# Another order inside layer 1's attention loop: masks, scatters and the normalised x at other places in the batch

## The chip, the cores and the metric

The kernel runs on one core of one Trainium2 chip. The metric is device time in microseconds for one execution of the whole kernel. Five engines work side by side and meet only through semaphores: TensorE (PE, with its weight loads as PEld), VectorE (DVE), ScalarE (ACT), GpSimd (POOL) and SyncE (SP), which here only issues DMA transfers. Each engine runs its own program strictly in the order in which it is written.

## What is computed

The reference runs two transformer layers over x of shape (16, 256, 256): 16 batches of 256 rows. Each layer is a cross-attention onto a context of 77 rows per batch, followed by a feed-forward network in which one of 8 experts is chosen for each row.

```python
x = x + tanh(g_xattn[0]) * L0_xattn(layernorm(x), ctx, ...)
x = x + tanh(g_ffn[0])   * L0_ffn(layernorm(x), ...)        # 8 experts, hidden size 1024
x = x + tanh(g_xattn[1]) * L1_xattn(layernorm(x), ctx, ctx, mask, ...)
x = x + tanh(g_ffn[1])   * L1_ffn(layernorm(x), ...)        # 8 experts, hidden size 256
# L1_xattn, 8 heads of 32:
scores = einsum(q, k) / sqrt(32) + mask * -1e9              # mask (16, 256, 77)
out = einsum(softmax(scores), v)
# L1_ffn: expert = argmax(x @ Wg + bg), y = gelu(x @ W1[e] + b1[e]) @ W2[e] + b2[e]
```

## The kernel before

Each layer has three stretches: a preamble, a loop over the 16 batches (the attention, and at its heels the choice of experts), and a loop over 39 tiles of 128 rows that have been sorted by expert. The change touches layer 1's attention loop and what stands right ahead of it and behind it. Every engine has its own version of that loop, written out by hand for each batch b; the order of the calls in it is the order of the work on that engine. `U` is 2 in layer 1: a batch has two units u of 128 rows, all heads together.

What the parts do, by engine, with the lines that the profile shows:

- **TensorE**, `batch1`: `turn_p` transposes the softmax of a unit (L997), `scores` makes the scores of the next batch (L984), `turn_rows` transposes the normalised rows of batch b-2 for the routing (L1057), `weigh_v` multiplies by v (L1023), `turn_x` transposes the normalised x of batch b+2 (L909), `project_q` makes its queries (L928), `route` makes the routing logits and the ranks within an expert (L1069, L1076, L1079).
- **VectorE**, `batch1` (not edited): `softmax_unit(b + 1, 0)` adds the mask to the scores (L1313), takes the row maximum (L1317) and subtracts it (L1318); `normalise(b, 0)` divides by the softmax's sum and adds to the residual rows (L1326, L1331, L1337); `row_stats(b - 1)` takes mean and variance of the finished rows (L1360, L1363); then `softmax_unit(b + 1, 1)`, `prep_stats(b + 3)` for the layernorm ahead of the attention (L1274, L1277), `normalise(b, 1)` and `choose(b - 2)`, which picks the expert and writes the slots of batch b-3 (L1382 to L1415; the slots are L1409).
- **ScalarE**, `batch1`: `pt_evac` copies the transposed softmax out of PSUM (L698), `rT_evac` the transposed rows (L728), `xT_evac` the transposed x (L672), `q_evac` the queries (L683); `exp_unit` is the exponential (L690), `x_apply` normalises x (L705), `row_apply` normalises the finished rows (L713).
- **POOL**: `scale_mask` multiplies a raw mask by -1e9 (L565) into one of two buffers, `make_kbd` (L571) and `build_v` (L590) lay out keys and values, `rstd_rows` (L540 to L547) and `rstd_batch` (L528 to L534) make the reciprocal standard deviations, `scatter(k)` writes the two tiles of batch k to the sorted rows in DRAM with two indirect DMAs (L553), once their slots are known.
- **SP** issues, per batch: `load_v` (L337), `load_mask` (L313), `load_batch` three batches ahead (L306) and two pieces of expert weights (L390).

The raw mask has one buffer: `load_mask(b)` waits until `scale_mask(b - 1)` has read it. The scaled masks have two; `scale_mask(b)` waits until the scores of batch b-2 are done with. One PSUM bank (7) serves `turn_x`, `project_q` and `turn_rows` in turn, and their semaphores keep that order. `rstd_batch(b + 1)` waits for `x_apply(b)`, `x_apply(b)` for `turn_x(b - 1)`, `route(b - 2)` for `normalise(b, 0)`, and `weigh_v(b, 1)` for the same.

Of the kernel before, what the change touches and what calls it, by code (L numbers as in the profile page):

```python
# [29 lines left out]
NB, S, D, Z = 16, 256, 256, 77  # L30
# [92 lines left out]
def flamingo_kernel(nc, x, ctx_in, mask, g_xattn, g_ffn,  # L123
                    w_q0, b_q0, w_kv0, b_kv0, w_o0, b_o0, w1_0, b1_0, w2_0, b2_0, wr0, br0,
                    w_q1, b_q1, w_k1, b_k1, w_v1, b_v1, wr1, br1, w1_1, b1_1, w2_1, b2_1, out):
    with ExitStack() as ctx:
# [162 lines left out]
        def _(sp):  # L289
# [131 lines left out]
            for L in (0, 1):  # L421
                if L == 0:
                    load_ctx(0, 0)
                    load_batch(0, 0, with_ctx=False)
                    load_consts(0)
                    load_biases(0)
                    sp.wait_ge(zeros_made, 1)
                    for n, slots in ((0, slice(0, 2)), (1, slice(0, 8)), (1, slice(8, NB))):
                        count, d = slots.stop - slots.start, D // ATT[n]["H"]
                        sp.dma_start(v_dram[n][slots, VROWS[n]:VROWS[n] + VPADS, :].rearrange("s r d -> r s d"),  # L430
                                     pad_rows[0:VPADS, 0:count * d].rearrange("r (s d) -> r s d", d=d)).then_inc(v_padded, 16)
                    for b in range(1, NB + 1):
                        if b < NB:
                            load_batch(0, b)
                        store_v(0, b - 1)
                        load_v(0, b - 1)
                        if b == NB - 1:
                            sp.wait_ge(bias_split, 1)
                        load_weights(0, b - 1)
                else:  # L440
                    sp.wait_ge(F["y_sb", 0], SLOT_TILES)
                    load_biases(1)
                    rows_back(sp, 0)
                    for b in range(3):
                        load_batch(1, b, with_ctx=False)
                    for b in range(NB):
                        store_v(1, b)
                        if b == 1:
                            load_v(1, 0)
                            load_mask(0)  # L450
                    sp.wait_ge(bias_split, 2)
                    for b in range(NB):
                        if b > 0:
                            load_v(1, b)
                            load_mask(b)
                        if b + 3 < NB:
                            load_batch(1, b + 3, with_ctx=False)
                        load_weights(1, b)
                if L == 0:
                    sp.wait_ge(A["av_ps", 0], ATT[0]["units"] * NB)  # L460
                    sp.dma_start(w2sb[:, VB0:E * 8, :], w2_0.rearrange("e (c p) n -> (e c) p n", p=P)[VB0:E * 8, :, :].rearrange("a p n -> p a n")
                                 ).then_inc(weights_loaded[L], 16)
                experts_io(L)
# [5 lines left out]
        def _(pool):  # L469
# [52 lines left out]
            for L in (0, 1):  # L522
# [72 lines left out]
                if L == 0:  # L595
                    pool.wait_ge(const_chain, c[0])
                    rstd_batch(0)
                    frame_v()
                    build_v(0)
                    pool.wait_ge(tanh_done, 1)  # L600
                    pool.tensor_scalar(gated_bo[:], gated_bo[:], tg[:, 0:1], None, ALU.mult).then_inc(tgb_done, 1)
                    pool.wait_ge(tgb_done, 1)
                    rstd_batch(1)


                    for b in range(NB):
                        if b > 0:
                            add_bias(b - 1, 1)
                        if b < NB - 1:
                            build_v(b + 1)  # L610
                        if b > 0:
                            rstd_rows(b - 1)
                        if b > 2:
                            scatter(b - 3)
                        if b < NB - 2:
                            rstd_batch(b + 2)
                        add_bias(b, 0)
                    add_bias(NB - 1, 1)
                else:
                    pool.wait_ge(F["y_sb", 0], SLOT_TILES)  # L620
                    frame_v()
                    make_kbd(0)
                    rstd_batch(0)
                    make_kbd(1)
                    scale_mask(0)
                    rstd_batch(1)
                    build_v(0)
                    rstd_batch(2)
                    for b in range(NB):
                        if b + 1 < NB:  # L630
                            scale_mask(b + 1)
                        if b + 2 < NB:
                            make_kbd(b + 2)
                        if b + 1 < NB:
                            build_v(b + 1)
                        if b > 0:
                            rstd_rows(b - 1)
                        if b + 3 < NB:
                            rstd_batch(b + 3)
                        if b > 2:  # L640
                            scatter(b - 3)


                rstd_rows(NB - 1)
                for k in range(NB - 3, NB):
                    scatter(k)

                def scatter_tile(i, r, m):
# [11 lines left out]
        def _(act):  # L660

            for L in (0, 1):
# [91 lines left out]
                else:  # L754
# [15 lines left out]
                            exp_unit(0, 0)  # L770
                            q_evac(1)
                    exp_unit(0, 1)
                    x_apply(2)

                def batch0(b):
                    if b > 1:
# [26 lines left out]
                def batch1(b):  # L803
                    pt_evac(b, 0)
                    if b > 1:
                        rT_evac(b - 2)
                    if b < NB - 2:
                        xT_evac(b + 2)
                    if b < NB - 1:
                        exp_unit(b + 1, 0)  # L810
                    pt_evac(b, 1)
                    if b < NB - 2:
                        q_evac(b + 2)
                    if b > 0:
                        row_apply(b - 1)
                    if b < NB - 1:
                        exp_unit(b + 1, 1)
                    if b < NB - 3:
                        x_apply(b + 3)

                for b in range(NB):
                    (batch0 if L == 0 else batch1)(b)
# [66 lines left out]
        def _(pe):  # L889
            pe.wait_ge(const_made, 2)  # L890
            for L in (0, 1):
# [264 lines left out]
                def batch1(b):  # L1156
                    turn_p(b, 0)
                    if b < NB - 1:
                        scores(b + 1, 0)
                    if b > 1:  # L1160
                        turn_rows(b - 2)
                    weigh_v(b, 0)
                    if b < NB - 2:
                        turn_x(b + 2)
                    turn_p(b, 1)
                    if b < NB - 1:
                        scores(b + 1, 1)
                    if b < NB - 2:
                        project_q(b + 2)
                    if b > 1:  # L1170
                        route(b - 2)
                    weigh_v(b, 1)

                for b in range(NB):
# [424 lines left out]
```

## Time and profile before

| | |
|---|---|
| three runs | 1039.52, 1040.68, 1044.71 us, median 1040.68 |
| profiled execution | 1041.39 us, of which the profile's span is 1039.6 us |
| PE busy | 895.3 us, 86% of the span |
| PEld busy | 772.8 us, 74% |
| DVE busy | 529.9 us, 51% |
| ACT busy | 493.3 us, 47% |
| POOL busy | 358.1 us, 34% |

The engine shares are means over the whole kernel. The two loops over expert tiles have TensorE busy nearly all the time; layer 1's attention loop, with what leads into it and out of it, lies between about 655 and 925 us of the span. In rows of the timeline the columns are start in us, duration in us, engine, line, operation, output<-input, shape, count, and in brackets the engine's idle time ahead of it with what ended that. An operation is named by its line. The granted clock is a share of TensorE's 2.4 GHz; 0.50 is 1.2 GHz.

### The profile page before, as it was taken

What the parts mean: (1) busy time and instruction counts of PE and PEld (TensorE: products, weight loads), DVE (VectorE), ACT (ScalarE), POOL (GpSimd) and SP (SyncE); (2) the same over time, 40 slices, a digit from 0 to 9 for tenths busy, and PEclk for the clock granted to TensorE, in tenths of its full rate; (3) what the DMA queues carried; (4) which work ended last, traced back from release to release, by engine and by line L of the source; (5) the groups of instructions that cost most, each with busy time, mean ns of one, the idle gap of its engine ahead of it and who ended that gap; (6) DMA issues with size and microseconds to landing.
All of it is one profiled execution on the core that took longest, in us unless ns stands there. A gap on an engine that the chain in (4) does not pass through costs nothing.

```text
span 1039.6 us, 21110 instructions
## 1 busy us (share of the span) xinstructions
PE 895.3 (86%) x6104; PEld 772.8 (74%) x6105; DVE 529.9 (51%) x1536; ACT 493.3 (47%) x1224; POOL 358.1 (34%) x608
## 2 busy tenths in 40 slices
PE   3799999999998299999999999787877778649995
PEld 2677787787776299999999999676766677537773
DVE  1667877877876412222222221247877777633331
ACT  1355555555554144444444444344545444326663
POOL 5233544444443301111111111314565555513432
PEclk9999999999999599999999999998988888759998
DMA  4432432432311341111011110232222222033330
GB/s 113 131 109 64 101 109 73 113 99 73 85 38 54 116 119 32 37 31 40 28 41 33 33 34 6 56 74 60 71 66 74 70 59 54 32 102 100 108 94 30
DMA packets 120471, 71.84 MB, mean 69 GB/s; under 512 B 76749, under 2 KB 114246, under 8 KB 120399
## 3 DMA queue, kind: packets, MB, share of 16 engines
q1 hardware_dynamic: 111519, 52.05, 19.7%
q0 software_dynamic: 6816, 16.92, 4.6%
q10 hardware_dynamic: 2064, 2.00, 0.6%
q8 instruction: 34, 0.56, 0.2%
q14 instruction: 38, 0.31, 0.1%
HBM read 48.39 MB, written 24.38 MB: 70 GB/s over the span
## 4 chain that ended last, share of the span: by engine, by line
PE 64%; DVE 12%; issue 10%; POOL 6%; ACT 3%; DMA 2%; SPq 1%; ACTq 1%; POOLq 0%; DVEq 0%
PE ps L1210 17%; PE ps L1221 16%; PE ps L1015 6%; PE ps L984 4%; PE ps L928 3%; DVE scratch L1317 3%; PE ps L1044 3%; DVE scratch L1313 2%; PE ps L997 2%; POOL slot_rows L553 2%; PE ps L1069 2%; PE ps L940 2%; PE ps L1196 2%; PE ps L943 1%; DVE scratch L1274 1%
## 5 line engine op out<-in xcount | busy, mean ns | idle before, releaser
L1210 PEld LDWEIGHTS ps<-scratch 128*128 128x128 f32 x1560 | 186.3, 194 | 18.7 <-issue 10.6
L1210 PE MATMUL ps<-scratch 128*128 128x128 f32 x1560 | 192.0, 279 | 6.0 <-ACT scratch L860 5.9
L1221 PE MATMUL ps<-w2sb,scratch 128*128 x780 | 184.5, 384 | 0.5 <-ACT scratch L868 0.5
L868 ACT ACTIVATE scratch<-ps,b1T 128x128 f32<-128x128 f32 x390 | 109.0, 378 | 115.5 <-PE ps L1221 114.2
L1221 PEld LDWEIGHTS ps<-w2sb,scratch 128*128 128x128 f32 x780 | 142.1, 190 | 21.8 <-issue 1.5
L652 POOL DMA_INDIRECT x_between_layers<-scratch,token_i x39 | 38.4, 984 | 264.8 <-DVE scratch L1554 258.1
L1546 DVE TENSOR_SCALAR scratch<-scratch 128x256 f32<-128x256 f32 x78 | 32.9, 422 | 168.0 <-PE ps L1196 157.0
L848 ACT ACTIVATE scratch<-w1sb 128x256 f32 (+1 forms) x117 | 69.5, 625 | 88.3 <-PE ps L1210 69.5
L690 ACT ACTIVATE scratch<-scratch 128x616 f32<-128x616 f32 x96 | 68.7, 715 | 56.2 <-DVE scratch L1318 54.1
L1023 PE MATMUL ps<-w2sb,scratch 128*128 128x132 f32 x384 | 62.2, 322 | 31.2 <-ACT scratch L698 30.6
L1015 PE MATMUL ps<-w2sb,scratch 128*128 128x136 f32 x640 | 85.7, 281 | 1.9 <-ACT scratch L698 1.9
L1015 PEld LDWEIGHTS ps<-w2sb,scratch 128*128 128x128 f32 x640 | 81.0, 190 | 5.7 <-issue 1.9
L1023 PEld LDWEIGHTS ps<-w2sb,scratch 128*128 128x128 f32 x384 | 55.7, 225 | 34.9 <-issue 33.2
L553 POOL DMA_INDIRECT slot_rows<-xres,slot_i x64 | 65.5, 1024 | 38.1 <-DVE slot_i L1409 25.2
L997 PE MATMUL ps<-ident,scratch 128*128 128x128 f32 x480 | 72.6, 284 | 6.6 <-DVE b2w L1254 3.4
L984 PE MATMUL ps<-scratch 64*128 64x308 f32 (+1 forms) x512 | 77.1, 400 | 1.0 <-ACT scratch L683 1.0
L698 ACT ACTIVATE scratch<-ps 128x384 f32<-128x384 f32 x192 | 72.7, 432 | 10.5 <-PE ps L997 10.4
L590 POOL TENSOR_TENSOR w2sb<-scratch,head_of_row 128x640 f32<-128x640 f32 (+1 forms) x64 | 65.6, 1045 | 11.5 <-DMA scratch<-v_rows 11.5
L997 PEld LDWEIGHTS ps<-ident,scratch 128*128 128x128 f32 x480 | 59.1, 148 | 9.2 <-ACT scratch L690 3.8
L928 PE MATMUL ps<-scratch,wq 128*128 128x256 f32 x256 | 63.8, 393 | 0.8 <-ACT scratch L672 0.8
L652 POOL DMA_INDIRECT out_dram<-scratch,token_i x39 | 38.9, 997 | 71.6 <-DVE scratch L1554 68.9
L1554 DVE SCALAR_TENSOR_TENSOR scratch<-ps,scratch 128x256 f32<-128x256 f32 x39 | 18.9, 484 | 84.1 <-PE ps L1221 84.1
(166 smaller groups left out, 1427.2 us busy)
## 6 DMA issues: line engine op xcount, KB each, us to landing
scratch<-slot_rows SPq DMA_DIRECT2D x78, 130.0 KB, 2.1
w1sb<-in_L_ffn_w_dram SPq DMA_DIRECT2D x16, 512.0 KB, 4.0
w2sb<-in_L_ffn_w_dram SPq DMA_DIRECT2D x13, 512.0 KB, 5.1
xres<-in_x_dram SPq DMA_DIRECT2D x16, 256.0 KB, 5.3
xres<-x_between_layers SPq DMA_DIRECT2D x16, 256.0 KB, 2.8
w1sb<-in_L_ffn_W_dram SPq DMA_DIRECT2D x16, 128.0 KB, 2.6
w2sb<-in_L_ffn_W_dram SPq DMA_DIRECT2D x16, 128.0 KB, 2.8
w2sb<-in_L_ffn_w_dram SPq DMA_DIRECT2D x1, 1536.0 KB, 8.1
```

Of the source, the lines that this page charges most:

```text
L553: pool.indirect_dma_start(slots_dram, bass.IndirectOffsetOnAxis(ap=slot_i[:, t:t + 1], axis=0), xres[:, t, :], None).then_inc(R["scattered ...
L652: pool.indirect_dma_start(dst, bass.IndirectOffsetOnAxis(ap=token_i[:, r:r + 1], axis=0), f_y[r], None, bounds_check=NB * S - 1, oob_is_er ...
L698: act.activation(pt[:, chunks, :].rearrange("p a b -> p (a b)"), ps[:, 4 + g, 0:(chunks.stop - chunks.start) * P], ACT.Copy).then_inc(A["p ...
L848: act.activation(w1_tile[:, :, cols], w1sb[:, bass.ds(e * NC, NC), cols], ACT.Copy).then_inc(F["w1b_done" if h else "w1a_done", L], 1)
L868: ins = act.activation(f_hT[:, n, :], ps[:, 2 * r + n // 4, (n % 4) * P:(n % 4 + 1) * P], ACT.Gelu, bias=b1T[:, n, bass.ds(e, 1)])
L928: ins = pe.matmul(ps[:, 7, f * S:(f + 1) * S], wq[:, k, f * P:(f + 1) * P], xT[:, k, :], start=(k == 0), stop=(k == NC - 1))
L984: ins = pe.matmul(ps[:, 2 * buf + g, q * w:(q + 1) * w], qT[half, c, j * P:(j + 1) * P], kbd[b % 2][half, c, 0:w], start=True, stop=True)
L997: ins = pe.transpose(ps[:, 4 + g, at:at + P], p_sb[u % 2][:, k * P:(k + 1) * P], ident[:])
L1015: ins = pe.matmul(ps[:, 6, (u % 2) * 136:(u % 2 + 1) * 136], pt[:, c, :], blocks[u % 2][:, c].rearrange("p h e -> p (h e)"), start=(c == 0 ...
L1023: ins = pe.matmul(ps[:, 6, g * 132:(g + 1) * 132], pt[:, c, :], blocks[g][:, k].rearrange("p h e -> p (h e)"), start=(k == 0), stop=(k == 2))
L1210: ins = pe.matmul(ps[:, 2 * r + n // 4, (n % 4) * P:(n % 4 + 1) * P], w1_tile[:, k, n * P:(n + 1) * P], f_xT[:, k, :], start=(k == 0), sto ...
L1221: ins = pe.matmul(ps[:, 6, 0:D], f_hT[:, k, :], flat(w2sb[:, bass.ds(e * KC + k, 1), :]), start=False, stop=(k == KC - 1))
```

## The change

In layer 1, on four engines, calls are put at other places; what each call does stays as it is.

- POOL: `scale_mask(1)` is called ahead of the loop, before `rstd_batch(2)`; inside the loop `scale_mask(b + 2)` takes the place of `scale_mask(b + 1)`, and `scatter(b - 4)` that of `scatter(b - 3)`. After the loop there are four batches left to scatter instead of three.
- SP: `load_mask(b)` stands ahead of `load_v(1, b)`.
- ScalarE: `x_apply(b + 2)` stands third in iteration b; before, it was called at the end of iteration b-1 (and the first of them ahead of the loop). `xT_evac(b + 2)` moves from there to behind `exp_unit(b + 1, 0)`, and `pt_evac(b, 1)` ahead of that exponential.
- TensorE: `turn_x(b + 2)` moves from behind `weigh_v(b, 0)` to behind `scores(b + 1, 1)`; `route(b - 2)` now comes ahead of `project_q(b + 2)`.

```diff
@@ SP
                         if b > 0:
+                            load_mask(b)
                             load_v(1, b)
-                            load_mask(b)
@@ POOL
                     scale_mask(0)
                     rstd_batch(1)
                     build_v(0)
+                    scale_mask(1)
                     rstd_batch(2)
                     for b in range(NB):
-                        if b + 1 < NB:
-                            scale_mask(b + 1)
                         if b + 2 < NB:
+                            scale_mask(b + 2)
                             make_kbd(b + 2)
...
-                        if b > 2:
-                            scatter(b - 3)
+                        if b > 3:
+                            scatter(b - 4)
...
-                for k in range(NB - 3, NB):
+                for k in range(NB - (3 if L == 0 else 4), NB):
                     scatter(k)
@@ ScalarE
                     exp_unit(0, 1)
-                    x_apply(2)
...
                     if b < NB - 2:
-                        xT_evac(b + 2)
+                        x_apply(b + 2)
+                    pt_evac(b, 1)
                     if b < NB - 1:
                         exp_unit(b + 1, 0)
-                    pt_evac(b, 1)
                     if b < NB - 2:
+                        xT_evac(b + 2)
                         q_evac(b + 2)
                     if b > 0:
                         row_apply(b - 1)
                     if b < NB - 1:
                         exp_unit(b + 1, 1)
-                    if b < NB - 3:
-                        x_apply(b + 3)
@@ TensorE
                     weigh_v(b, 0)
-                    if b < NB - 2:
-                        turn_x(b + 2)
                     turn_p(b, 1)
                     if b < NB - 1:
                         scores(b + 1, 1)
                     if b < NB - 2:
-                        project_q(b + 2)
+                        turn_x(b + 2)
                     if b > 1:
                         route(b - 2)
+                    if b < NB - 2:
+                        project_q(b + 2)
                     weigh_v(b, 1)
```

## Rows read from the trace of the kernel before

**Rows 1.** Chain of waits between POOL's iterations 6 and 7: start, us, what.
```profile
787.53 1.10 POOL slot_rows L553
...
789.96 0.63 POOL maskneg L565
```

**Rows 2.** Table by stage: length, busy us per engine (count), granted clock, DMA share, GB/s.
```profile
735.30:874.18 138.88, 110.82 (x801) 98.19 (x802) 101.74 (x311) 67.87 (x143) 82.35 (x151) 0.89 0.24 66
744.00:757.90 13.90, 10.71 (x91) 9.06 (x89) 10.17 (x31) 6.52 (x15) 8.19 (x16) 1.00 0.24 70
760.00:764.00 4.00, 3.53 (x16) 3.56 (x17) 1.07 (x2) 1.08 (x3) 3.63 (x5) 0.50 0.19 67
874.18:887.05 12.87, 11.54 (x95) 9.99 (x94) 9.30 (x28) 5.63 (x12) 7.01 (x12) 0.97 0.21 55
```

**Rows 3.** VectorE's timeline in iteration 7.
```profile
790.71 0.80 DVE L1313 TENSOR_TENSOR scratch<-ps,maskneg 128x616 f32<-128x616 f32 x1 [2.98 <-POOL maskneg L565]
...
792.38 1.11 DVE L1318 TENSOR_TENSOR scratch<-scratch 128x616 f32<-128x616 f32 x1
...
793.63 0.42 DVE L1331 TENSOR_TENSOR scratch<-ps,scratch 128x256 f32<-128x256 f32 x1
...
795.39 0.25 DVE L1363 BATCH_NORM_AGGREGATE scratch<-scratch 128x2 f32<-128x6 f32 x2
...
797.19 0.80 DVE L1318 TENSOR_TENSOR scratch<-scratch 128x616 f32<-128x616 f32 x1
...
798.97 0.18 DVE L1326 RECIPROCAL scratch<-ps 128x8 f32<-128x8 f32 x1
...
801.47 0.18 DVE L1415 TENSOR_TENSOR one_hot<-scratch 128x16 bf16<-128x16 f32 x1
```

**Rows 4.** POOL's timeline in iteration 7.
```profile
791.22 1.61 POOL L590 TENSOR_TENSOR w2sb<-scratch,head_of_row 128x384 f32<-128x384 f32 x2
...
797.24 0.81 POOL L547 TENSOR_TENSOR scratch<-scratch,xres 128x2 f32<-128x2 f32 x1
```

**Rows 5.** TensorE's timeline from iteration 4's first weigh_v to iteration 5's.
```profile
746.48 1.59 PE L1023 MATMUL ps<-w2sb,scratch 128*128 128x132 f32 x12 [1.36 <-ACT scratch L698]
...
749.70 1.99 PE L928 MATMUL ps<-scratch,wq 128*128 128x256 f32 x8
752.38 1.12 PE L1069 MATMUL ps<-wr,scratch 128*128 128x88 f32 x8 [0.69 <-DVE scratch L1331]
...
753.47 1.60 PE L1023 MATMUL ps<-w2sb,scratch 128*128 128x132 f32 x12
...
757.49 0.66 PE L1057 MATMUL ps<-ident,scratch 128*128 128x128 f32 x4 [1.15 <-ACT scratch L713]
760.47 2.98 PE L1023 MATMUL ps<-w2sb,scratch 128*128 128x132 f32 x12 [2.33 <-ACT scratch L698]
```

**Rows 6.** ScalarE's timeline in iteration 7.
```profile
798.08 1.09 ACT L713 ACTIVATE scratch<-xres,scratch 128x256 f32<-128x256 f32 x2 [2.07 <-POOL scratch L547]
```

**Rows 7.** SP's issue of weights in iteration 9, and the landing of the mask loads (L313).
```profile
794.40 0.47 SPq L390 DMA_DIRECT2D w1sb<-in_L_ffn_W_dram  x1
...
DMA to landing us min/median/max: 2.1/2.2/2.8
```

**Rows 8.** Timelines of POOL and VectorE in the first iterations.
```profile
700.55 0.61 POOL L565 TENSOR_SCALAR scratch<-scratch 128x154 f32<-128x154 f32 x1 [18.04 <-DMA scratch<-in_mask_BxSxS_ff_dram]
...
711.35 0.80 DVE L1313 TENSOR_TENSOR scratch<-ps,maskneg 128x616 f32<-128x616 f32 x1 [1.69 <-POOL maskneg L565]
...
724.13 0.80 DVE L1313 TENSOR_TENSOR scratch<-ps,scratch 128x616 f32<-128x616 f32 x1 [1.28 <-POOL scratch L565]
```

**Rows 9.** Timelines of VectorE and POOL behind the loop.
```profile
905.60 0.25 DVE L1363 BATCH_NORM_AGGREGATE scratch<-scratch 128x2 f32<-128x6 f32 x2
...
906.89 0.19 POOL L540 COPY xres<-scratch 128x2 f32<-128x2 f32 x1
...
915.15 0.96 POOL L553 DMA_INDIRECT slot_rows<-xres,slot_i  x1 [4.06 <-DVE slot_i L1409]
```

## The prediction, made before the changed kernel was run

> **What bounds the kernel now.** I read the chain of waits first, in the part of the span where layer 1's attention loop runs. From iteration 3 on it repeats one circle: POOL's two scatters (L553), POOL's mask scaling (L565), then VectorE's first operation on the next batch's scores (L1313) [rows 1]. VectorE's program has no gap inside an iteration; its only idle time stands ahead of that L1313: 2.98 us, ended by POOL L565 [rows 3]. The reader is to see why: scatter(b-3) stands at the end of POOL's iteration b, it needs the slots that choose(b-2) writes at the end of VectorE's iteration b, and scale_mask(b+2), the first thing in POOL's next iteration, is queued behind it. So VectorE's whole iteration, the scatters and the mask add up, one after the other.
>
> The table by stage gives the size: ten iterations take 138.88 us, 13.89 each, with VectorE busy 101.74 and TensorE 110.82 of it at a mean granted clock of 0.89 [rows 2]. VectorE's timeline of iteration 7 shows its own work: from 790.71 to the end of the last small operation at 801.65, 10.94 us [rows 3]. 13.89 less 10.94 is the 2.95 us that scatters and mask cost in every iteration.
>
> Below, D is the start of L1313 in an iteration, and times are counted from D = 790.71. Then L1318 runs at 1.67, L1331 ends at 3.34, the row statistics end at 4.93, the second L1318 runs at 6.48 to 7.28, normalise(b,1) starts at 8.26 (prep_stats ends just ahead of it), and the iteration ends at 10.94 [rows 3].
>
> **The change part by part.**
>
> *Mask two batches ahead, scatter a batch later.* Nothing is added: as many L565, L553 and DMA issues as before. scale_mask(b+2) now ends an iteration before its L1313 wants it. scatter(b-4) needs slots written in VectorE's iteration b-1, so POOL waits there for nothing but its place behind rstd_batch, which follows prep_stats. The circle is cut, and its 2.95 us per iteration go.
>
> *What is late next: VectorE itself.* One iteration then follows the last as soon as its work is done. Its work has two sizes in the trace. L1318, with both inputs in SBUF, takes 0.80 us alone and 1.11 beside POOL's build_v (L590), and POOL's L547 takes 0.81 where L1318 runs [rows 3, 4]; so 10.6 without such a meeting and 10.9 with one. In the new order POOL's run of scatter, mask, make_kbd, build_v starts after rstd_batch (about 9.9) and takes 2.4 + 0.6 + 0.7 + 1.6 us (two scatters from 787.53 to 789.96; make_kbd as the gap between L565's end and L590's start) [rows 1, 4], so the mask falls at about 1.4 to 2.0 of the next iteration, make_kbd to 2.7 and build_v to 4.3. There both L1318 (1.67) and L1337 (two SBUF inputs, right after L1331 at 3.34) meet POOL. The bound below is 10.6 (no meeting), above 12.2 (each meeting waits out a whole 0.8 us instruction of L590). I take 11.0, between one and two meetings at the 0.31 us that rows 3 show.
>
> The Trainium skill ("SBUF — State Buffer", section "Who interferes with whom") says that a VectorE instruction with two SBUF inputs and a GpSimd instruction that reads SBUF exclude each other for the whole instruction, and that the one that starts first goes on. The 0.81 us of L547 agrees; L1318 lost 0.31 where about 0.45 of L590 was left. By that rule alone the period would lie nearer 11.5 than 11.0, and the sum 5 us higher.
>
> *TensorE.* Its program is shortened by nothing, so I checked whether it fits. From one first weigh_v to the next at full clock it is 13.99 us less the idle 0.69, 1.15 and 2.33: 9.8 us of work [rows 5]. It fits under 11.0 with 1.2 to spare. Its tight place is the run from normalise(b,0) to normalise(b,1): in the new order route(b-2), project_q(b+2) and weigh_v(b,1) all lie between, where before project_q came ahead of route. From 3.34: route 1.09 (to the next start), project_q 1.99, weigh_v 1.60 [rows 5], together 8.0 against 8.26. It fits by 0.2 to 0.3 us, at full clock.
>
> *x_apply and turn_x later.* x_apply(b+2) moves from the end of ScalarE's iteration b-1 to the third place of iteration b. It needs rstd_batch(b+2), done at 9.9 of the iteration before, and runs from about 10.3 to 11.4; turn_x(b+2), now behind the second scores, is reached at 12.4 or later, and route waits for normalise at 11.0 + 3.34 = 14.3. So it hides with some 1.5 us of cover; without that cover its 1.09 us, read from the same operation on rows [rows 6], would go on TensorE's run. Its removal from the end of the iteration lets pt_evac(b,0) come directly behind exp(b,1); before, it stood behind x_apply, which waited for POOL, and that is what left TensorE 2.33 us idle ahead of weigh_v [rows 5]. row_apply stays behind rstd_rows (7.3), so exp(b,1), pt_evac and weigh_v(b,0) come at 8.4, 9.1 and about 9.8: needed by D + 2.7 of the next iteration, 13.7, so 2.3 us of cover after the 1.6 of weigh_v.
>
> *SP's queue.* load_mask(b) goes ahead of load_v(b). It is issued after load_v, load_batch and both weights of the turn before, at 0.4 to 0.5 us each some 2 us after build_v ends, and lands 2.2 us (2.8 at most) after issue [rows 7]. POOL asks for it some 8 us after build_v, so it hides with 3 us of cover. load_v, load_batch and the weights come 0.5 us later, with several us of cover each. Behind load_mask's wait on scale_mask stands load_v, but that scaling is done by then.
>
> *The ramp.* rstd_batch(2) now stands behind scale_mask(1), whose mask is there only at 700.55 [rows 8]; x_apply(2) falls behind that, which delays project_q(2) and weigh_v(0,1) by some 2 to 3 us. Against it, the waits of VectorE's iterations 1 and 2 for their masks go: 1.69 and 1.28 [rows 8]. TensorE's own waits in there can change by 1.5 us either way, which I put at nothing. Gain 3.0 (1.5 to 4.5).
>
> *The tail.* In iteration 13 VectorE has no prep_stats, 1.0 us less: 10.0 against 12.87 [rows 2], gain 2.9. rstd_rows(15) started at 906.89, behind scatter(12), though its statistics were there at 905.85 [rows 9]; now scatter(12) stands behind it: gain 1.0. The fourth pair of scatters after the loop (2.4 us) is hidden in the 4.06 us that POOL waits for the slots of batch 14 [rows 9]; uncovered it would cost its 2.4.
>
> **The sum.** Ten iterations: 138.9 − 10 × 11.0 = 28.9. Iteration 13: 2.9. Ramp: 3.0. Tail: 1.0. Together 35.8. The profiled execution took 1041.4 us (span 1039.6), 0.7 above the median of 1040.7 of the three runs shown, so 1041.4 − 35.8 = 1005.6 us.
>
> **The rivals.**
>
> *TensorE's clock.* The granted clock was 0.50, the 1.2 GHz level, from 760 to 764, after TensorE had sat idle 1.15 and 2.33 us in short order; the 12 pieces of weigh_v then took 2.98 us instead of 1.60. After the single idle of 1.36 us weigh_v took 1.59, and that iteration ran at 1.00 [rows 2, 5]. The new order leaves one idle of some 1.2 us, just ahead of route, which speaks for the full clock. If it falls there all the same, route and project_q double: 3 us less the 0.3 of slack, so some 2.7 per iteration, 13.7 in place of 11.0. In every iteration that is 30 us back (1035), in one of two, as the mean of 0.89 suggests at the worst, about 1020.
>
> *Meetings of POOL and VectorE at full length.* 12.2 per iteration instead of 11.0 costs 11 × 1.2 = 13 us: 1019. The 0.31 in rows 3 speaks against it. The skill's rule named above stands behind it.
>
> *Slower than before.* TensorE stays at 1.2 GHz through the loop: 9.8 us become 19.6, TensorE is the bound, and the loop takes 11 × (19.6 − 13.9) = 63 us more, less 4 elsewhere: 1100. It decides once an iteration takes over 14.3. Against it: the mean of 0.89 over ten iterations shows that the clock came back each time.
>
> *The change does not do what it says.* The mask would have to land 11 us later than worked out for L1313 to wait as before, or POOL's queue be late by as much; then only ramp and tail are left: 1037.
>
> **How the numbers follow.** Forecast as summed 0.75 (its own range 998 to 1014: a period of 10.6 to 11.5 is −4.4 to +5.5, the ramp 1.5 each way, the tail 1); clock 0.13; meetings 0.07; slower 0.03; no effect 0.02. The range 996 to 1020 takes in the forecast, the meetings and the milder half of the clock rival. A measurement of this kernel tells about 0.5% from no change, 5 us: faster 0.95, same 0.02, slower 0.03.
>
> **What the profile after would show.** L1313 without an idle of 3 us ahead of it and no chain through L553; iterations some 11.0 us apart; POOL's scatters released by nothing from VectorE; L1318 and L1337 longer than 0.80 and 0.48 where POOL works; TensorE's one idle ahead of L1069, ended by VectorE L1331; granted clock near 1.00. Wrong would be an idle ahead of L1326 ended by weigh_v (TensorE late), a clock near 0.5 in L928, or L565 waiting for its DMA.

## The result, and the profile after

Four executions of the changed kernel took 1008.46 to 1010.11 us, median 1009.12; the kernel before, on the same chip, took 1039.52 to 1044.71, median 1040.98. The ratio is 0.9689 (95% interval 0.9662 to 0.9717): 3.1% faster. The profiled execution took 1008.56 us, its span is 1006.8, so 32.8 us less than the span of before. The forecast was 1005.6.

In the changed kernel every line behind ScalarE's part carries a number lower by 2: VectorE's first operation on the scores, L1313 before, is L1311 now; L1318 is L1316, L1337 is L1335, the slots' cast L1409 is L1407, weigh_v L1023 is L1021. POOL's numbers are the same. D_b is the start of that first operation in iteration b. The span then falls into five stretches:

| stretch, us | before | after | gained | forecast |
|---|---|---|---|---|
| start to D_0 | 701.30 | 700.25 | 1.05 | 0 |
| D_0 to D_3 (ramp) | 34.00 | 31.78 | 2.22 | 3.0 |
| D_3 to D_13 (ten iterations) | 138.88 | 111.13 | 27.75 | 28.9 |
| D_13 to D_14 (iteration 13) | 12.87 | 12.27 | 0.60 | 2.9 |
| D_14 to the end | 152.55 | 151.37 | 1.18 | 1.0 |

The table by stage of the profile after, for the loop and for iteration 13 (length, busy us of TensorE, its weight loads, VectorE, ScalarE and POOL, granted clock, DMA share, GB/s); it answers to [rows 2]:

```profile
732.03:843.16 111.13, 97.46 (x793) 84.23 (x792) 103.73 (x311) 66.56 (x142) 82.27 (x146) 1.00 0.28 78
843.16:855.43 12.27, 11.28 (x95) 9.79 (x95) 11.63 (x28) 6.37 (x15) 10.26 (x15) 1.00 0.24 73
```

The clock rose from 0.89 to 1.00, so the same TensorE work is busy for 97.46 instead of 110.82 us. VectorE is busy for 103.73 of 111.13 us: it is the bound now.

VectorE's timeline in iteration 8 after, against [rows 3]:

```profile
787.33 0.80 DVE L1311 TENSOR_TENSOR scratch<-ps,scratch 128x616 f32<-128x616 f32 x1
788.17 0.80 DVE L1315 TENSOR_REDUCE scratch<-scratch 128x8 f32<-128x616 f32 x1
789.00 0.88 DVE L1316 TENSOR_TENSOR scratch<-scratch 128x616 f32<-128x616 f32 x1
...
790.49 1.01 DVE L1335 SCALAR_TENSOR_TENSOR xres<-scratch,tg,xres 128x256 f32<-128x256 f32 x1
...
794.11 0.80 DVE L1316 TENSOR_TENSOR scratch<-scratch 128x616 f32<-128x616 f32 x1
...
796.55 0.48 DVE L1335 SCALAR_TENSOR_TENSOR xres<-scratch,tg,xres 128x256 f32<-128x256 f32 x1
...
798.50 0.80 DVE L1311 TENSOR_TENSOR scratch<-ps,maskneg 128x616 f32<-128x616 f32 x1
```

No row has a bracket: nothing is waited for, and the next iteration begins 11.17 us later. What is longer than it was is the first L1335, 1.01 us, while the second in the same iteration takes 0.48, as both did in the kernel before. POOL's timeline beside it, against [rows 1, 4]:

```profile
786.48 1.10 POOL L553 DMA_INDIRECT slot_rows<-xres,slot_i  x1 [0.16 <-issue]
787.88 0.96 POOL L553 DMA_INDIRECT slot_rows<-xres,slot_i  x1 [0.30 <-issue]
788.91 0.62 POOL L565 TENSOR_SCALAR maskneg<-scratch 128x154 f32<-128x154 f32 x1
789.51 0.93 POOL L571 TENSOR_TENSOR scratch<-w2sb,headmask 128x308 f32<-128x308 f32 x1
790.40 1.79 POOL L590 TENSOR_TENSOR w2sb<-scratch,head_of_row 128x384 f32<-128x384 f32 x2
```

The scatters are released by nothing from VectorE, and the mask is there at 789.53, 9.0 us before the L1311 at 798.50 that wants it. make_kbd (0.70 when alone) stands at 789.51 to 790.44, beside L1316; build_v (two instructions, 1.61 when alone) at 790.40 to 792.19, across L1335 at 790.49 to 791.50.

TensorE's timeline around the same iteration, against [rows 5]:

```profile
786.49 1.59 PE L1021 MATMUL ps<-w2sb,scratch 128*128 128x132 f32 x12 [0.86 <-DVE row_base L1384]
...
790.51 1.13 PE L1067 MATMUL ps<-wr,scratch 128*128 128x88 f32 x8 [0.57 <-DVE scratch L1329]
...
791.60 1.97 PE L926 MATMUL ps<-scratch,wq 128*128 128x256 f32 x8
793.41 1.51 PE L1021 MATMUL ps<-w2sb,scratch 128*128 128x132 f32 x12
```

Two idles, 0.86 and 0.57 us, where the kernel before had 1.15 and 2.33 in a row. Iteration 13 has a row that no iteration before had: VectorE's cast of two slots, elsewhere 0.17 us, and POOL beside it:

```profile
852.82 2.18 DVE L1407 CAST slot_i<-scratch 128x2 int32<-128x2 f32 x1
```
```profile
852.37 0.96 POOL L553 DMA_INDIRECT slot_rows<-xres,slot_i  x1 [0.30 <-issue]
853.36 1.62 POOL L590 TENSOR_TENSOR w2sb<-scratch,head_of_row 128x384 f32<-128x384 f32 x2
```

Behind the loop, POOL's timeline against [rows 9]: rstd_rows(15) starts 0.07 us after its statistics (L1361 ends at 873.04), no longer behind scatter(12), and POOL's wait for the slots of batch 14 has shrunk from 4.06 to 1.52 us, since it holds the fourth pair of scatters.

```profile
873.11 0.19 POOL L540 COPY xres<-scratch 128x2 f32<-128x2 f32 x1 [0.92 <-DVE scratch L1361]
...
881.35 0.96 POOL L553 DMA_INDIRECT slot_rows<-xres,slot_i  x1 [1.52 <-DVE slot_i L1407]
```

### The profile page after: what moved, and what is told of

It reads as the page before. It is cut to its first block, busy times and chain, and to the rows that moved or that the text cites. A ratio compares the mean times of both kernels' runs of the same rounds, so it can differ in the third digit from the quotient of the medians.

```text
span 1006.8 us, 21110 instructions
## 1 busy us (share of the span) xinstructions
PE 883.0 (88%) x6104; PEld 759.4 (75%) x6105; DVE 533.9 (53%) x1536; ACT 492.8 (49%) x1224; POOL 362.7 (36%) x608
## 4 chain that ended last, share of the span: by engine, by line
PE 68%; DVE 14%; issue 7%; ACT 3%; DMA 3%; POOL 2%; SPq 1%; ACTq 1%; POOLq 0%; DVEq 0%
PE ps L1208 18%; PE ps L1219 17%; PE ps L1013 7%; PE ps L982 4%; PE ps L926 4%; PE ps L1042 3%; DVE scratch L1315 3%; PE ps L995 2%; DVE scratch L1311 2%; PE ps L938 2%; PE ps L1067 2%; PE ps L1194 2%; PE ps L941 2%; DVE scratch L1329 1%; DVE scratch L1358 1%
## 5 line engine op out<-in xcount | busy, mean ns | idle before, releaser
L1208 PEld LDWEIGHTS ps<-scratch 128*128 128x128 f32 x1560 | 187.8, 196 | 19.3 <-issue 11.2
L1219 PEld LDWEIGHTS ps<-w2sb,scratch 128*128 128x128 f32 x780 | 142.6, 191 | 21.6 <-issue 1.3
L1013 PEld LDWEIGHTS ps<-w2sb,scratch 128*128 128x128 f32 x640 | 81.9, 192 | 5.7 <-issue 1.9
L995 PE MATMUL ps<-ident,scratch 128*128 128x128 f32 x480 | 69.9, 277 | 5.7 <-ACT scratch L690 3.2
L590 POOL TENSOR_TENSOR w2sb<-scratch,head_of_row 128x640 f32<-128x640 f32 (+1 forms) x64 | 68.3, 1087 | 11.6 <-DMA scratch<-v_rows 11.6
L995 PEld LDWEIGHTS ps<-ident,scratch 128*128 128x128 f32 x480 | 56.7, 144 | 8.2 <-ACT scratch L690 3.8
L1021 PE MATMUL ps<-w2sb,scratch 128*128 128x132 f32 x384 | 53.0, 291 | 9.0 <-DVE row_base L1384 7.6
L1021 PEld LDWEIGHTS ps<-w2sb,scratch 128*128 128x128 f32 x384 | 49.7, 201 | 13.1 <-issue 12.3
```

The costliest lines, as they stand in the source:

```text
L995: ins = pe.transpose(ps[:, 4 + g, at:at + P], p_sb[u % 2][:, k * P:(k + 1) * P], ident[:])
L1013: ins = pe.matmul(ps[:, 6, (u % 2) * 136:(u % 2 + 1) * 136], pt[:, c, :], blocks[u % 2][:, c].rearrange("p h e -> p (h e)"), start=(c == 0 ...
L1021: ins = pe.matmul(ps[:, 6, g * 132:(g + 1) * 132], pt[:, c, :], blocks[g][:, k].rearrange("p h e -> p (h e)"), start=(k == 0), stop=(k == 2))
L1208: ins = pe.matmul(ps[:, 2 * r + n // 4, (n % 4) * P:(n % 4 + 1) * P], w1_tile[:, k, n * P:(n + 1) * P], f_xT[:, k, :], start=(k == 0), sto ...
L1219: ins = pe.matmul(ps[:, 6, 0:D], f_hT[:, k, :], flat(w2sb[:, bass.ds(e * KC + k, 1), :]), start=False, stop=(k == KC - 1))
```

## The experiments

Twelve kernels ran, on three chips, four executions each; the kernel before ran beside each set at a median of 1042.85, 1041.70 and 1041.79 us. The stretches are those of one profiled execution; "period" is the time from one D to the next in the steady part of the loop. The lines shift with the edits: VectorE's have the numbers of the kernel before in e1, e2, e3 and e12, one more than in the changed kernel in e5 and e10, two more in e6.

| kernel | median us | ratio to before | ramp | ten iterations | iteration 13 | rest |
|---|---|---|---|---|---|---|
| e1, POOL's mask and SP only | 1016.88 | 0.9757 | 36.39 | 108.87 | 10.93 | 155.02 |
| e2, POOL's scatter only | 1030.71 | 0.9885 | 32.95 | 129.33 | 10.69 | 153.18 |
| e3, all of POOL, and SP | 1024.37 | 0.9802 | 36.60 | 119.22 | 12.67 | 150.73 |
| e4, ScalarE and TensorE only | 1063.86 | 1.0200 | 31.57 | 158.48 | 16.13 | 154.52 |
| e7, all but the scatter | 1009.64 | 0.9695 | 30.80 | 109.06 | 10.17 | 155.25 |
| e11, all but TensorE's order | 1013.40 | 0.9730 | 33.64 | 111.81 | 12.97 | 153.66 |
| e12, all but ScalarE's order | 1021.55 | 0.9805 | 36.04 | 117.09 | 12.95 | 152.40 |
| a0, the changed kernel again | 1009.78 | 0.9698 | 30.16 | 110.74 | 12.26 | 152.63 |
| e5, build_v held | 1003.94 | 0.9645 | 31.50 | 106.26 | 10.25 | 152.63 |
| e6, build_v(15) behind the cast | 1010.88 | 0.9706 | 30.82 | 111.18 | 11.76 | 150.88 |
| e8, rstd_batch(2) earlier | 1009.06 | 0.9692 | 29.26 | 111.17 | 12.27 | 151.64 |
| e10, e5 and e8 together | 999.80 | 0.9604 | 29.36 | 106.77 | 10.25 | 151.35 |

a0 shows how far one profile can be trusted. Two executions of the same kernel agree in the ten iterations to 0.4 us and in iteration 13 to 0.01, but the ramp took 31.78 and 30.16, the rest 151.37 and 152.63, and D_0 lay at 700.25 and 702.01. The ramp's difference goes with TensorE's granted clock: 0.54 from 704.5 to 710.5 us in the first, 1.00 in the second.

> The changed kernel itself once more, on the same chip as the three beside it. Every theory: 1008 to 1011 us, and the same iterations of 11.17 us. What may differ is the start of the loop, D_0: it lay between 700.3 and 704.9 us in the profiles so far, by what TensorE's clock and the loads were in layer 0 and in layer 1's preamble.

**Which part of the change brings the time.** Four kernels took parts of it onto the kernel before.

e1: `scale_mask` ahead on POOL, `load_mask` ahead of `load_v`, nothing else. POOL's part of the edit:

```diff
+                    scale_mask(1)
                     rstd_batch(2)
                     for b in range(NB):
-                        if b + 1 < NB:
-                            scale_mask(b + 1)
                         if b + 2 < NB:
+                            scale_mask(b + 2)
```

> Masks scaled two batches ahead (POOL and SP); scatter, ScalarE and TensorE stay in the order of the kernel before. Theory (the circle from the slots over the scatter to the mask sets the period, and taking the mask out of it is enough): L1313 no longer waits for L565; the loop falls from 13.9 to about 11.2 to 11.8 us per iteration, total 1010 to 1018. Rival (the gain needs ScalarE's and TensorE's new order, because x_apply, still at the end of ScalarE's iteration, holds up pt_evac and weigh_v): 12.5 or more per iteration with idle time ahead of normalise, total 1025 or more.

It took 1016.88 us (interval of the ratio 0.9731 to 0.9784). VectorE waits for POOL nowhere from D_1 on, and the period is 10.91 us, shorter than the changed kernel's and than the 11.2 to 11.8 expected: scatter(b-3) still waits some 0.9 us for the slots, which moves POOL's run later, and VectorE's L1337 then takes 0.79 to 0.83 us, not 1.01. The wait that bound the kernel is gone by this edit alone. What e1 lacks lies outside the ten iterations: the stretch behind D_14, 155.02 us, where one L1318 takes 2.87, as in e7 below, and a ramp of 36.39 us, longer than before's 34.00, with VectorE waiting for weigh_v(0,1). VectorE's rows, one L1313 of the loop and that wait:

```profile
793.58 0.80 DVE L1313 TENSOR_TENSOR scratch<-ps,scratch 128x616 f32<-128x616 f32 x1
```
```profile
708.97 0.21 DVE L1326 RECIPROCAL scratch<-ps 128x8 f32<-128x8 f32 x1 [3.62 <-PE ps L1023]
```

e2: `scatter(b - 4)` in place of `scatter(b - 3)`, nothing else.

> Scatters a batch later, all else as before. Theory: the scatter no longer waits for the slots, but it still stands between rstd_batch and the mask, so a shorter circle takes over: prep_stats ends at D + 8.3, rstd_batch 1.5, two scatters 2.4, mask 0.7: 13.2 per iteration in place of 13.9, L1313 still released by L565 after about 2.3 us of idle; total 1032 to 1036. Rival (the scatter's wait for the slots is the whole cause): about 11 per iteration, total near 1010.

1030.71 us (0.9857 to 0.9913), just under the range expected; the period, 13.19, is as the theory had it. POOL's scatters start 0.16 us after rstd_batch instead of waiting for the slots, but the mask is still queued behind them, and VectorE's timeline has

```profile
800.11 0.80 DVE L1313 TENSOR_TENSOR scratch<-ps,scratch 128x616 f32<-128x616 f32 x1 [2.26 <-POOL scratch L565]
```

Cutting the circle at the slots is worth 0.7 of the 2.98 us; cutting it at the mask is worth all of it.

e3: both of these edits, ScalarE and TensorE as before.

> All of the change on POOL and SP (mask ahead, scatter later), with ScalarE and TensorE in the order of before. Theory: VectorE's own work bounds it, 11.2 per iteration, total 1009 to 1013. Rival (ScalarE's and TensorE's order carries part of the gain): TensorE is late for normalise(b,1), or its clock falls in the idle ahead of weigh_v; 11.8 or more per iteration, total 1016 or more.

1024.37 us (0.9754 to 0.9851), the ten iterations 119.22 us: worse than the mask alone. The theory fell, its rival held, but not in every execution: three of the four took 1023.78 to 1024.98 us at a mean granted clock of 0.948 to 0.950, the fourth 1016.20 at 0.955, no more than e1. In the profiled one, of 1024.98 us, TensorE's timeline has two calls of weigh_v eleven us apart:

```profile
762.61 1.59 PE L1023 MATMUL ps<-w2sb,scratch 128*128 128x132 f32 x12 [1.36 <-ACT scratch L698]
...
773.79 2.98 PE L1023 MATMUL ps<-w2sb,scratch 128*128 128x132 f32 x12 [1.69 <-ACT scratch L698]
```

and VectorE's between and behind them:

```profile
765.15 1.02 DVE L1337 SCALAR_TENSOR_TENSOR xres<-scratch,tg,xres 128x256 f32<-128x256 f32 x1
...
776.81 0.21 DVE L1326 RECIPROCAL scratch<-ps 128x8 f32<-128x8 f32 x1 [1.10 <-PE ps L1023]
```

With the scatters free of the slots POOL's run comes earlier and L1337 takes 1.02 us (0.82 in e1). In the next iteration TensorE, whose pt_evac stands behind x_apply, is idle for 1.69 us instead of 1.36, weigh_v runs at the 1.2 GHz level, and now VectorE waits for it. From there on iterations take some 11.6 and 12.6 us by turns, one 13.87. From D_4 on e1 has idles of 1.34 to 1.50 at the same place, and its ten iterations ran at 1.00, e3's at 0.93. That the longer L1337 is what tips it is read from these rows; no run tried it alone, and the length of one idle doesn't settle it: in e3's own ramp weigh_v took 1.59 us after idles of 2.02 and 2.60.

e4: ScalarE's and TensorE's order, nothing else.

> Only ScalarE's and TensorE's new order; POOL and SP as before. Theory: the circle over scatter and mask stays, 13.9 per iteration, total 1038 to 1042. Rival (a good part of the gain is TensorE's, by a clock that stays up and no idle ahead of weigh_v): 1030 or less.

1063.86 us, 2.0% slower than before (1.0164 to 1.0235); both theories missed. The mask wait stays, 2.98 us in each iteration from D_4 on, and TensorE's idle time, which the old order broke into pieces, stands in one piece ahead of route. VectorE's row, then TensorE's:

```profile
798.31 0.80 DVE L1311 TENSOR_TENSOR scratch<-ps,maskneg 128x616 f32<-128x616 f32 x1 [2.98 <-POOL maskneg L565]
```
```profile
801.70 2.01 PE L1067 MATMUL ps<-wr,scratch 128*128 128x88 f32 x8 [3.82 <-DVE scratch L1329]
...
803.68 3.76 PE L926 MATMUL ps<-scratch,wq 128*128 128x256 f32 x8
807.24 1.96 PE L1021 MATMUL ps<-w2sb,scratch 128*128 128x132 f32 x12
```

and VectorE's timeline behind it:

```profile
809.23 0.21 DVE L1324 RECIPROCAL scratch<-ps 128x8 f32<-128x8 f32 x1 [2.60 <-PE ps L1021]
```

route, project_q and part of weigh_v(b,1) run at 1.2 GHz (granted clock 0.50 from 802 to 807 us), in just the run of work that leads from normalise(b,0) to normalise(b,1). That is the prediction's first rival, by the mechanism it named: it needs the long idle ahead of route, and with the mask wait gone that idle is 0.57.

Three kernels took one part out of the changed one.

e7: scatters as before.

> The changed kernel, with the scatters where they were: scatter(b-3) in the loop and three batches behind it. Theory (the mask ahead cuts the circle alone; the later scatter only moves POOL's run earlier, into normalise(b,0)): no wait of VectorE for POOL, POOL's run begins some 0.5 us later, L1335 takes about 0.8, the period is 10.9, and in iteration 13 scatter(10) stands behind the cast, so that it takes 10.2 us: the whole 1003 to 1006. Rival (the scatter's wait for the slots makes something of POOL late again, build_v or rstd_rows, as in the kernel before): a period of 11.5 or more, the whole over 1012.

1009.64 us: no difference from the changed kernel (1009.12 and 1009.78). The loop was as the theory said, a period of 10.90 and iteration 13 at 10.17 us, together 4.2 us better; its total was not, as the stretch behind D_14 takes 155.25 us, some 3 more. There its POOL's rows are

```profile
856.51 1.61 POOL L590 TENSOR_TENSOR w2sb<-scratch,head_of_row 128x384 f32<-128x384 f32 x2
...
873.79 1.09 POOL L553 DMA_INDIRECT slot_rows<-xres,slot_i  x1 [2.02 <-DVE slot_i L1407]
...
876.16 0.19 POOL L540 COPY xres<-scratch 128x2 f32<-128x2 f32 x1
```

and VectorE's, then TensorE's:

```profile
855.92 2.87 DVE L1316 TENSOR_TENSOR scratch<-scratch 128x616 f32<-128x616 f32 x1
```
```profile
859.42 2.01 PE L1067 MATMUL ps<-wr,scratch 128*128 128x88 f32 x8 [2.87 <-DVE scratch L1329]
```

build_v(15) stands behind scatter(10), which now waits for the slots, and falls on L1316, which takes 2.07 us longer. TensorE is idle for 2.87 us ahead of route, not much more than the 2.61 of the changed kernel, but here route (2.01 instead of 1.13 us) is at the 1.2 GHz level from its start. And rstd_rows(15), L540 at 876.16, stands behind scatter(12) again. So the later scatter pays at the loop's end what it costs inside it: nothing in sum, beside the new order. With the old order it cost 7.5 us by the medians (e3 against e1), in three executions of four.

e11: TensorE in its old order. e12: ScalarE in its old order.

> The changed kernel with TensorE's calls in the order of the kernel before (turn_x behind the first weigh_v, project_q ahead of route); masks, scatters, SP and ScalarE as changed. Theory (what let TensorE keep up is that pt_evac(b,0) no longer stands behind x_apply, and that is ScalarE's order): no idle of 2.3 us ahead of weigh_v(b,0), the clock near 1.00 from iteration 4 on, a period of 11.0 to 11.6, the whole 1007 to 1014 us. Rival (TensorE's order is what pays, since turn_x now stands where x_apply is surely done): periods that alternate at 11.6 to 12.5 with an idle of TensorE over 2 us, the whole 1018 to 1026.

> The changed kernel with ScalarE's calls in the order of the kernel before (x_apply at the end of the batch before, xT_evac ahead of exp, pt_evac(b,1) behind it); masks, scatters, SP and TensorE as changed. Theory (ScalarE's order is what pays): pt_evac(b,0) stands behind x_apply again, TensorE is idle for over 2 us ahead of weigh_v(b,0) in some iterations, its clock falls there and VectorE waits for weigh_v: the whole 1017 to 1026 us. Rival (TensorE's order alone is enough): periods of 11.0 to 11.3 at full clock, the whole 1007 to 1012.

e11 took 1013.40 us (0.9705 to 0.9755), e12 1021.55 (0.9773 to 0.9837), both as the theory had it. In e11 the period is 11.17 at a clock of 1.00. The first row below is e11's TensorE: its one idle over 1 us stands ahead of project_q and costs nothing there. What it lost lies in the ramp, 33.64 us at a granted clock of 0.90 against 31.78 at 0.89 and 30.16 at 0.99, and in smaller pieces in the other stretches.

```profile
794.96 1.99 PE L926 MATMUL ps<-scratch,wq 128*128 128x256 f32 x8 [1.30 <-ACT scratch L672]
```

e12 has the old trouble again in some iterations, TensorE's row and VectorE's behind it:

```profile
796.11 2.98 PE L1023 MATMUL ps<-w2sb,scratch 128*128 128x132 f32 x12 [2.33 <-ACT scratch L698]
```
```profile
799.13 0.21 DVE L1326 RECIPROCAL scratch<-ps 128x8 f32<-128x8 f32 x1 [1.11 <-PE ps L1023]
```

So beside POOL's edits ScalarE's new order is worth some 12 us, TensorE's some 4. SP's edit ran only together with the mask's.

**Where the rest of VectorE's time is.** Three edits of the changed kernel, and two of them together.

e5: POOL holds build_v.

```diff
                         if b + 1 < NB:
+                            pool.wait_ge(A["res_done", 1], TPB * b + 1)
                             build_v(b + 1)
```

> The changed kernel, with build_v(b+1) held in every iteration until normalise(b,0) has written its rows. Theory (normalise's L1335 takes 1.01 us instead of 0.48 because POOL's make_kbd and build_v read SBUF beside it, and that is what makes the period 11.17 instead of 10.6): L1335 back at about 0.5 to 0.75, the period 10.6 to 10.9, the whole 1003 to 1006 us. Rival (L1335 is longer for a reason of its own, or the held build_v meets the next operations of VectorE as long): the period stays at 11.1 to 11.2, the whole at 1008 to 1010.

1003.94 us (0.9624 to 0.9667), the period 10.64, as the theory had it. VectorE's row and POOL's in iteration 8:

```profile
788.48 0.48 DVE L1336 SCALAR_TENSOR_TENSOR xres<-scratch,tg,xres 128x256 f32<-128x256 f32 x1
```
```profile
789.04 1.61 POOL L590 TENSOR_TENSOR w2sb<-scratch,head_of_row 128x384 f32<-128x384 f32 x2 [0.62 <-DVE xres L1336]
```

0.53 us came back in every iteration, and build_v itself is back from 1.79 to 1.61. The cast of iteration 13 takes 0.17 here too, and the iteration 10.25, because build_v(15) is held past it.

e6: one wait more on POOL, in iteration 13 alone.

```diff
                         if b > 3:
                             scatter(b - 4)
+                        if b == NB - 3:
+                            pool.wait_ge(R["slot_done", 1], b - 2)
```

> The changed kernel, with one wait more on POOL at the end of iteration 13: build_v(15) starts only when the slots of batch 10 are cast. Theory (the cast L1407 took 2.18 us because build_v, L590, ran beside it): the cast is back at 0.17 although scatter(9) still runs beside it, iteration 13 takes 10.2 us instead of 12.27, the whole 1006.5 to 1008. Rival (it is the second scatter, L553, that holds the cast): the cast still takes over 0.6 us.

1010.88 us: no gain. The cast did go back to 0.17 us, and beside it the second scatter ran as before, so build_v held it, not the scatter. But build_v only moved half a microsecond on, to the next two-input operation. VectorE's rows, then POOL's:

```profile
856.52 0.17 DVE L1409 CAST slot_i<-scratch 128x2 int32<-128x2 f32 x1
...
857.01 1.69 DVE L1415 TENSOR_TENSOR one_hot<-scratch 128x16 bf16<-128x16 f32 x1
```
```profile
857.03 1.62 POOL L590 TENSOR_TENSOR w2sb<-scratch,head_of_row 128x384 f32<-128x384 f32 x2
```

Iteration 13 took 11.76 us instead of the 10.2 expected. The mechanism held, the cure didn't: an operation that is moved has to be given a place, not a delay.

e8: on POOL, `rstd_batch(2)` ahead of `scale_mask(1)`.

> The changed kernel, with rstd_batch(2) ahead of scale_mask(1) on POOL, so that x_apply(2) and turn_x(2) don't wait for the second mask. Theory (the ramp gained 2.2 instead of 3.0 or more because x_apply(2), released at 701.7 behind that mask, makes turn_x(2), project_q(2) and weigh_v(0,1) late and VectorE waits 3.07 us for the last): the wait falls to 1.5 us or less, D_0 to D_3 takes 29 to 30.5 us instead of 31.8, the whole 1006.5 to 1008. Rival (TensorE at 1.2 GHz is what makes weigh_v(0,1) late, with or without x_apply): the ramp stays at 31 to 32 us, the whole at 1008.5 to 1010.

1009.06 us: no difference. ScalarE's rows of x_apply(2), the changed kernel's and then e8's:

```profile
701.70 1.09 ACT L705 ACTIVATE scratch<-xres,scratch 128x256 f32<-128x256 f32 x2 [5.30 <-POOL scratch L534]
```
```profile
698.80 1.08 ACT L705 ACTIVATE scratch<-xres,scratch 128x256 f32<-128x256 f32 x2
```

x_apply(2) no longer waits, VectorE's wait of 3.07 us is gone, and the ramp took 29.26 us. But a0, without the edit, took 30.16: of the 2.5 us that the two profiles differ by, 1.6 come without the edit where the clock is up. Whether the other 0.9 is the edit's isn't settled by these runs.

e10: e5 and e8 together.

> The changed kernel with both edits that shortened a part of it: rstd_batch(2) ahead of scale_mask(1), and build_v(b+1) held until normalise(b,0) has written its rows. Theory (the two parts add): D_0 to D_3 some 29 us, a period of 10.6, iteration 13 at 10.2, from D_0 to the end some 298.5 us (306.6 in the changed kernel, 300.6 with the held build_v alone), the whole 1000 to 1003 us. Rival (the hold delays TensorE in the ramp or the clock falls in the shorter iterations): no better than the hold alone, 1003.2 to 1005.

999.80 us (0.9576 to 0.9633), just under the range that the theory gave: the fastest here, 4.0% faster than before and 10.0 us below a0 beside it on the chip. Its ramp is 29.36, its period 10.64, the rest 151.35; the table by stage has its ten iterations:

```profile
728.83:835.60 106.77, 97.13 (x792) 84.01 (x791) 99.40 (x311) 67.76 (x142) 76.14 (x147) 1.00 0.29 82
```

Against e5, on another chip, it is 4.1 us faster; the ramps differ by 2.1, and in the rest it is 1.3 faster and D_0 came 1.3 earlier, which neither edit touches.

## Why the prediction was right, and where it missed

**The wait, and what is late next: right.** L1311 waits for nothing, no scatter stands in the chain of waits through the loop, and VectorE is the bound. e1 and e2 show that it is the mask's place that does it. The later scatter, which the prediction put into the same step without a price of its own, brings nothing beside the new order.

**The period: 11.17, predicted 11.0.** The two operations were the right ones, L1316 (L1318 before) and L1335 (L1337 before), and the places of POOL's run were right within 0.6 us (build_v ends 4.86 after D, predicted 4.3). The step that failed is the size of the meetings, "between one and two meetings at the 0.31 us that rows 3 show", and which of them is large. L1316, beside the mask's scaling and the start of make_kbd, lost 0.08; L1335, beside build_v, lost 0.53. 10.56 (e5's iterations 3 and 4, where both take 0.80 and 0.48) + 0.08 + 0.53 = 11.17. That the two together come to 0.61, as two meetings at 0.31 would, is luck: neither cost 0.31. On ten iterations that is 1.7 us; the gain came out 1.15 below the forecast since D_3 to D_4 and D_4 to D_5 (11.25 and 10.54) differ from the rest. e5, which moves build_v alone, shows the 0.53 to be build_v's.

The Trainium skill ("SBUF — State Buffer", section "Who interferes with whom") has the second party blocked for the whole instruction. In the loop the traces bear this out in part: L1335 lost 0.53 beside the first of build_v's two instructions, which took 0.82, as alone, and the second took 1.01. In iterations 13 and 14 the block was longer than one instruction: the cast, L1415 in e6 and L1316 in e7 ended 0.02, 0.05 and 0.67 us behind the end of both.

**Iteration 13: gained 0.6, predicted 2.9.** This is the largest miss. "In iteration 13 VectorE has no prep_stats, 1.0 us less: 10.0" held for VectorE's own work, and e5 and e7 show 10.25 and 10.17. What failed is that nothing was to meet there. Without rstd_batch, which falls away in the same iterations, POOL doesn't wait for prep_stats either; its scatter(9) and build_v(15) come early and fall on choose. The prediction looked for meetings in the two large operations alone and let the small ones of choose, 0.17 us each, pass; the cast lost 2.01. The same section of the Trainium skill names casts among the VectorE operations that can take the port pair that GpSimd uses, where their operands meet certain conditions; the 2.18 us fit that, and no run here varied the operands.

**The ramp: 2.2 and 3.8 in two profiles, predicted 3.0 (1.5 to 4.5).** The delay behind scale_mask(1) is there: x_apply(2) at 701.70, and VectorE waits 3.07 us for weigh_v(0,1) where the clock was low, 0.40 in a0 where it wasn't. The prediction named a delay of 2 to 3 us behind that mask, but its 3.0 is the sum of the two mask waits alone: the delay was put at nothing. That the measured gains lie on both sides of 3.0 goes with TensorE's clock and is luck.

**The tail: 1.2, and −0.1 in a0, predicted 1.0.** rstd_rows(15) starts at once and the fourth pair of scatters is hidden, as said (1.52 of the 4.06 are left). That 1.0 us comes out at the end isn't shown: the stretch varies by 1.3 between two runs of one kernel.

**TensorE: fits, by another count of idles.** Predicted were one idle of some 1.2 us ahead of route and a slack of 0.2 to 0.3 for weigh_v(b,1). There are two, 0.86 and 0.57, because weigh_v(b,0) also waits for choose to read the bank that both use (L1384), a wait that the prediction didn't have; and with route at 3.18 after D and weigh_v(b,1) ending at 7.59, ahead of normalise(b,1) at 8.55, the slack is 0.96. The full clock followed, as said. e12 bears out the cause given for the 2.33 us idle: with ScalarE's old order, in which pt_evac stands behind x_apply, it is back in two of the ten iterations.

**The start: 1.05 us that no term held.** D_0 lies between 699.47 and 704.86 us in the thirteen profiles of edited kernels, and the same kernel had 700.25 and 702.01. It lies within that scatter and counts as chance. Without it the terms gained 31.75 where 35.8 were forecast, and of the 4.05 us that lack, iteration 13 is 2.3.

**The rivals.** The fall of the clock didn't come to the loop of this kernel (1.00 in the ten iterations; 0.54 in a piece of one ramp), but it is what e3, e4 and e12 have, and it makes e4 2% slower than before. In those the idle stands where pt_evac follows x_apply on ScalarE (e3, e12) or where the mask wait stays (e4), and the change does away with both. The first doesn't suffice by itself: e1 has it too, and its ten iterations kept 1.00. The meetings at full length came, once, in iteration 13, in an operation that the prediction didn't look at.

## What to carry to other kernels

When a wait is cut out of a loop, list what each engine now runs beside what, down to the operations of 0.2 us and in the last iterations too, where calls fall away and the engines shift against each other. A reorder whose parts seem independent can be worth more or less than their sum: here one half alone made the kernel 2% slower, and two edits that each made it faster were, in three executions of four, worth less together than one of them, as TensorE's clock fell. Two profiles of this kernel agreed to 0.4 us in 111 in the steady loop, but only to 1.6 in the ramp.

## What the runs showed of the hardware

- A VectorE operation can end far behind its own work when POOL's build_v comes close to it: the cast 0.17 to 2.18 us, L1415 0.17 to 1.69, L1316 0.80 to 2.87. In the first and the last of these its row starts 0.54 and 0.59 us ahead of the row of build_v, so the order of the rows' starts doesn't tell who waits.
- POOL pays as well: make_kbd takes 0.93 beside VectorE's L1316 and 0.70 otherwise, build_v 1.79 and 1.61.
- A scatter of POOL beside the cast costs the cast nothing: 0.17 in e6 beside the second scatter.
- The length of one idle doesn't tell what clock TensorE has behind it. weigh_v took 2.98 us, the 1.2 GHz level, after idles of 1.69 (e3) and 2.33 (e12), but 1.59, the 2.4 GHz level, after 1.34 to 1.50 (e1), 1.82 (e12), 2.02 and 2.60 (e3's ramp).
- The level can also come late: in the changed kernel's iteration 14 route took 1.13 us, full clock, after an idle of 2.61, and the weigh_v behind it 2.39.
